# Attention kernel with a riding feed-forward: one DVE order, one ACT copy and one gate moved around the last head group

## The edit

On DVE, in slots LAST-2, LAST-1 and LAST (54, 55, 56), `ot_low(u + 1)` now comes before `turn_blocks(u + 3)`, and `add_y` of slot LAST-1 stands where it stands in the other slots, behind the turn. Before, the order was turn, `add_y`, `ot_low` in slots 54 and 56, and turn, `ot_low`, `add_y` in slot 55. On ACT, the high parts of the last output weights (heads 2 and 3 of the last group) are made ahead of the exponentials in slot LAST-1 and no longer behind them; the copy of `lb_rows` into `b_stack` moves in slot LAST from behind the exponentials to behind `store_pt`; and the exponential of row 0's gate comes ahead of `store_pt` in slot LAST+2. POOL's program is as it was: in slot LAST it is `b_low` (which waits for that copy), `pt_low(58)`, `power(0)`.

```diff
                 parts = output_parts(u)
-                if w == 0 or u == -1:
+                if w == 0 or u in (-1, LAST - 1):
                     for o_group, h in parts[:2]:
                         high_o(o_group, h)
                 if unit(u + 3):
                     exps(u + 3)
-                if u == LAST:
-                    act.wait_ge(lb_in, 16)
-                    copy(b_stack[0:STACK, :], lb_rows).then_inc(bsel_hi, 1)
                 if u == -1:
                     store_pt(1)
                     store_ot(0)
                     for o_group, h in parts[2:]:
                         high_o(o_group, h)
-                elif w:
+                elif w and u != LAST - 1:
                     for o_group, h in parts:
                         high_o(o_group, h)
...
                 if unit(u + 1) and u != -1:
                     store_ot(u + 1)
+                if u == LAST + 2:
+                    gate_exp(row)
...
                 if unit(u + 2) and u != -1 and not pt_early(u + 2):
                     store_pt(u + 2)
-                if row is not None:
+                if u == LAST:
+                    act.wait_ge(lb_in, 16)
+                    copy(b_stack[0:STACK, :], lb_rows).then_inc(bsel_hi, 1)
+                if row:
                     gate_exp(row)
...
                 if row is not None:
                     gate_logits(row)
+                if LAST - 2 <= u <= LAST:
+                    ot_low(u + 1)
                 if unit(u + 3):
                     turn_blocks(u + 3)
                 if u == -1:
                     pt_low(1)
-                if unit(u) and projects_first(u) and u != LAST - 1:
+                if unit(u) and projects_first(u):
                     add_y(u)
-                if unit(u + 1):
+                if unit(u + 1) and not LAST - 2 <= u <= LAST:
                     ot_low(u + 1)
-                if u == LAST - 1:
-                    add_y(u)
```

## The computation

```python
# x (8,128,512) as (2,256,512) pairs in the helper's shapes; 32 query heads, 8 key/value heads, head dim 128
x = x + attention(layernorm(x), ctx)          # per batch b of 8, 128 rows each
#   q = (ln(x) @ Wq + bq); k, v = split(ctx @ Wkv + bkv)
#   attn = softmax(q k^T * 128**-0.5); o = attn v; out = o @ Wo + bo
x = x + ffn(layernorm(x))
#   y = x @ W_base^T + b_base
#   z = x @ A[active]^T; alpha = softmax(log(prior + 1e-12) + router logits)   (4 active experts, rank 8)
#   y + 2 * sum_e alpha_e * (z_e @ B_e^T)
```

## Where the time went without the edit

| | us |
|---|---|
| median of 3 runs | 571.08 (570.77 to 571.44) |
| profiled execution's own time | 571.72 |
| its span in the profile | 569.9 |
| PE busy | 561.5 (99%) |
| DVE busy | 370.4 (65%) |
| ACT busy | 329.7 (58%) |
| POOL busy | 294.0 (52%) |
| PE share of the chain that ended last | 92% |

### Its profile

How to read it: one execution, slowest core, us unless ns; L and a number is a source line. 1 busy time by engine, 2 the same in 40 slices (tenths; PEclk the granted TensorE clock), 3 DMA queues, 4 the chain that set the end, 5 groups by cost and what they waited for, 6 DMA issues and landing times.

```text
span 569.9 us, 8998 instructions
## 1 busy us (share of the span) xinstructions
PE 561.5 (99%) x2802; PEld 472.5 (83%) x2802; DVE 370.4 (65%) x658; ACT 329.7 (58%) x982; POOL 294.0 (52%) x301
## 2 busy tenths in 40 slices
PE   8999999999999999999999999999999999989997
PEld 7888888888888888888888888888888888778886
DVE  3773130467786777667766777687667676888755
ACT  5345466575647665666656575646664765664522
POOL 2457597663775473627334652556263525473422
PEclk9999999999999999999999999999999999999999
DMA  8987847356544653564355444544554446332401
GB/s 279 349 212 200 271 131 258 87 151 201 153 113 112 180 160 86 148 167 141 83 149 173 135 117 137 171 113 112 154 148 124 118 111 173 105 91 66 123 37 56
DMA packets 78068, 84.01 MB, mean 147 GB/s; under 512 B 8447, under 2 KB 51455, under 8 KB 77765
## 3 DMA queue, kind: packets, MB, share of 16 engines
q1 hardware_dynamic: 77892, 83.16, 50.5%
q0 software_dynamic: 128, 0.27, 0.1%
HBM read 54.04 MB, written 29.36 MB: 146 GB/s over the span
## 4 chain that ended last, share of the span: by engine, by line
PE 92%; DVE 3%; ACT 2%; DMA 1%; issue 1%; SPq 0%; ACTq 0%
PE out_ps L1410 28%; PE score_ps L1382 9%; PE qx_ps L1318 5%; PE qx_ps L1320 5%; PE qx_ps L1319 5%; PE att_ps L1318 4%; PE att_ps L1319 4%; PE att_ps L1320 4%; PE qy_ps L1318 4%; PE qy_ps L1320 4%; PE qy_ps L1319 4%; PE score_ps L1318 2%; PE score_ps L1319 2%; PE score_ps L1320 2%; PE qy_ps L1480 2%; PE out_ps L1319 1%
## 5 line engine op out<-in xcount | busy, mean ns | idle before, releaser
L872 ACT ACTIVATE prob<-score_ps,neg_max 128x128 f32<-128x128 f32 x256 | 90.7, 367 | 128.3 <-DVE neg_max L1126 128.3
L591 POOL TENSOR_TENSOR wq_lo<-sum_q,wq_hi 128x256 fp32r<-128x256 f32 x64 | 53.2, 838 | 116.1 <-ACT wq_hi L775 116.1
L1410 PE MATMUL out_ps<-wo_hi,ot_hi 128*128 128x512 f32 x224 | 87.3, 390 | 0.6 <-DVE ot_lo L1152 0.6
L1410 PE MATMUL out_ps<-wo_hi,ot_lo 128*128 128x512 f32 x224 | 87.7, 392 | 0.0
L1410 PE MATMUL out_ps<-wo_lo,ot_hi 128*128 128x512 f32 x224 | 87.6, 391 | 0.0
L591 POOL TENSOR_TENSOR wq_lo<-raw_q,wq_hi 128x256 fp32r<-128x256 f32 x48 | 43.4, 913 | 34.8 <-ACT wq_hi L775 34.8
L885 ACT ACTIVATE ot_hi<-att_ps,bias_v 128x512 fp32r<-128x512 f32 x64 | 45.0, 703 | 19.8 <-PE att_ps L1320 19.8
L1152 DVE SCALAR_TENSOR_TENSOR ot_lo<-att_ps,bias_v,ot_hi 128x512 fp32r<-128x512 f32 x64 | 46.9, 733 | 12.1 <-ACT ot_hi L885 10.9
L1318 PE MATMUL qx_ps<-xn_hi,wq_hi 128*128 128x512 f32 x128 | 53.2, 415 | 0.0
L1062 DVE TENSOR_TENSOR pt_lo<-pt_raw,pt_hi 128x512 fp32r<-128x512 f32 x58 | 49.0, 844 | 5.2 <-ACT pt_hi L775 4.7
L872 ACT ACTIVATION_READ_ACCUMULATOR prob<-score_ps,neg_max 128x1 f32 x256 | 52.2, 204 | 0.0
(11 more groups left out here) (234 smaller groups left out, 1340.6 us busy)
## 6 DMA issues: line engine op xcount, KB each, us to landing
pt_kept<-turned SPq DMA_DIRECT2D x256, 64.0 KB, 1.8
pt_raw<-pt_kept SPq DMA_DIRECT2D x64, 256.0 KB, 2.6
raw_q<-in_wq SPq DMA_DIRECT2D x32, 256.0 KB, 3.6
raw_o<-in_wo SPq DMA_DIRECT2D x32, 256.0 KB, 3.4
v_kept<-vst SPq DMA_DIRECT2D x16, 256.0 KB, 4.2
k_kept<-kst SPq DMA_DIRECT2D x12, 256.0 KB, 3.5
ctx_raw<-in_ctx_t SPq DMA_DIRECT2D x8, 256.0 KB, 5.8
raw_v<-in_wv SPq DMA_DIRECT2D x8, 256.0 KB, 5.4
```

The source lines that it names most:

```text
L591: return nc.gpsimd.tensor_tensor(dst, a, b, ALU.subtract)
L872: last = nc.scalar.activation(prob[:, h, :], score_ps[:, par, h * P:(h + 1) * P], ACT.Exp, bias=neg_max[:, par, h:h + 1], accum_out=exp_su ...
L1410: ins = nc.tensor.matmul(project_bank(u)[:, :], s[:, par, cols], m, start=(h == 0 and i == 0), stop=(h == H - 1 and i == 2))
```

## Expected

The prediction took PE, busy for 99% of the span, as the bound; +0.95 us for the late transpose less 0.35 us for the sooner gate gave +0.6 us, so 571.6 us, range 570.7 to 572.5.

## Measured

Change in run time: +0.28%.

| | before | changed |
|---|---|---|
| median of 17 runs each, us | 570.78 (570.44 to 572.22) | 572.50 (571.47 to 575.97) |
| ratio, 95% interval | | 1.0028 (1.0017 to 1.0040) |
| profiled execution's own time, us | 571.72 | 572.39 |
| its span, us | 569.9 | 570.6 |
| PE busy, us | 561.5 | 561.3 |

The account below looks back on a forecast made before the run.

Parts of the forecast that it names:

- the right places: PE waits before projections 55, 56 and 57 (0.62, 0.56, 1.28 us) and 0.34 us for the gated low-rank product.
- the right sign: Whole kernel: slower, by a sum of +0.95 - 0.35 = +0.6 us.
- the case to which it had given 0.18: Whole kernel: slower by over 0.2%, chance 0.18.
- Nothing is gained by permuting turn, addition and ot_low in slots 54 and 55: DVE, slots 54 and 55: the three run back to back behind the normalisation; the last ends as before, within 0.1 us.
- idle help: ACT: the earlier output weights free an engine that was not what PE waited for; nothing gained.
- ot_low(57) stands idle 0.6 us for ot_hi(57): DVE, slot 56: free near 503.6, it waits until 504.18; projection 57 starts near 506.2 instead of 505.62, 0.6 us later.
- The late copy and the 0.6 us together cost 0.95 us, not one on top of the other: Copy near 504.65 delays POOL's power to 508.7, row 0's transpose to 509.5 from 508.53: about 0.95 us late, the 0.6 included.
- The sooner gate takes away 0.34 us: PE, gated low-rank product: the earlier gate removes its 0.34 us wait, perhaps a little of the addition behind; -0.35 in the sum.

## Afterwards

### Why the prediction was too small

The prediction named the right places and the right sign. It gave 571.6 us (0.5 us over a median of 571.08), a range of 570.7 to 572.5, and a chance of 0.75 that the time would change by less than 0.2%. Measured was 572.50 us, at the very top of that range, and a ratio of 1.0028 (1.0017 to 1.0040), 1.6 us: the case to which it had given 0.18.

The terms used below: unit u is projected by PE in slot u ("projection 57") when DVE has made `ot_low(57)`, the low part of its attention output, and has done `add_y(56)`, the addition of the projection before. The turn is DVE's 32x32 transpose of a unit's probabilities. `pt_hi` and `pt_low` are the high and low parts of the turned probabilities, made when two DMAs have brought them back. Row 0's transpose is the first work of the feed-forward on PE, and it needs row 0's `power` from POOL and its norm from DVE. The early weights are the high parts of the last output weights, which ACT now makes sooner. Times "from the LoRA transposes" are counted from PE's transposes of the LoRA weights in slot 55, since the work ahead of them ends up to 1.9 us earlier or later from trace to trace.

**The main cause.** PE is the bound, and in slots 56 and 57 it now waits more: projection 57 waits 2.05 us for DVE (1.28 before) and row 0's transpose waits 0.65 us (nothing before), while 0.34 us at the transpose of the gated low-rank product `za` is saved. From the LoRA transposes to the transpose of `za` in slot 59 the trace has 29.21 us against 28.11. Both the new DVE order and the late copy into `b_stack` have a part in it: with the DVE order put back the same stretch was 28.66 us, and with the copy put back 29.88 us, of which 1.39 us are a slower clock. On the kernel before, the late copy alone gave 28.42 us (ratio 1.0021). The DVE order alone gave 29.54 us and a ratio of 1.0034 (1.0022 to 1.0046), no less than the whole change: without the early weights it costs in slot 55 too.

**"Nothing is gained by permuting turn, addition and ot_low in slots 54 and 55".** Right for slot 54: 0.58 us of wait against 0.62. Right for slot 55 of the changed kernel as well (0.53 against 0.56), though only because the high parts of the last output weights were moved: with the DVE order alone, `ot_low(56)` stood idle 0.71 us for `ot_hi(56)`, which ACT makes behind those weights, and projection 56 waited 1.21 us. So the early weights were not idle help, as the prediction had it; they hide the cost of the order in that slot.

**"ot_low(57) stands idle 0.6 us for ot_hi(57)".** The size was right by luck; the cause in the changed kernel was another. With the new order in slots 54 and 56 alone it stood 0.62 us and projection 57 waited 0.68 us longer. In the changed kernel it did not stand at all; instead the normalisation before it was late, since `pt_low(57)` on DVE took 1.78 us in place of 0.69. The prediction took over the time at which DVE came free in the old trace and put such a delay at nothing. `pt_low(57)` reads two SBUF operands, and it began within a pair of POOL operations that also read SBUF and ended 0.54 us behind them. The early weights had brought this pair forward, by 1.8 us from the LoRA transposes. The Trainium skill, page "SBUF — State Buffer", section "Who interferes with whom", states that a VectorE instruction with two SBUF inputs contends with a GpSimd instruction that reads SBUF, that the port pair they share is an exclusive lock, and that issue order decides who blocks. The traces agree: DVE took 1.78 us where it began 0.06 us behind POOL's second operation; with the weights moved alone both began in the same hundredth of a microsecond, and there DVE took 0.68 us and POOL's pair 3.09 in place of 2.54. In the two traces with early weights and the new order DVE paid, in the two with early weights and the old order POOL did.

**"The late copy and the 0.6 us together cost 0.95 us, not one on top of the other".** This term was mis-sized. From the LoRA transposes to row 0's transpose the changed kernel has 19.45 us against 18.00 before: 1.45 us, and less 0.34 us at `za` that is the traced loss of 1.10. What was missed is a path from slot 55: its turn now goes out behind `ot_low(56)`, so the two DMAs of unit 58 are issued 0.63 us later, `pt_hi(58)` waited 0.71 us for them on ACT, and the copy stands behind `pt_hi(58)`. The copy began 14.78 us behind the LoRA transposes, where the prediction had it at 14.12. With the late copy alone it began at 14.09, and with the DVE order put back in the changed kernel at 14.15: the prediction was right for the old order. On POOL the low part of `b_stack`, `pt_low(58)` and row 0's power follow the copy in program order.

**"The sooner gate takes away 0.34 us".** The wait of 0.34 us went away, but it needs no sooner gate: it went away too with the late copy alone, where PE arrives 0.6 us later, and with the DVE order alone. It stayed, at 0.37 us, with the new order in slots 54 and 56 alone. No run moved the gate by itself, so what it is worth is not shown.

**What was not seen at all: the clock.** Eight of the changed kernel's 17 runs had a mean granted clock of 0.997, and none of 45 recorded runs of the kernel before. Those eight have a median of 572.95 us, the other nine 572.00. Against 570.78 before, the nine are 1.2 us slower, near the 1.10 us of the trace, and the eight are about 1.0 us slower still. In the one trace that caught it (the changed kernel with the copy put back) the granted clock fell to its 1.2 GHz level within a wait of 2.32 us in front of projection 57 and cost 1.39 us. Every altered kernel had some such runs, from 2 of 12 to 4 of 6. In the changed kernel itself no trace caught it, so that it falls at the same wait there is argued. The kernel with the DVE order put back, whose longest wait in those slots was 1.05 us, had it in 6 of 11 runs, and the place is open there. With the new order in slots 54 and 56 alone the four such runs were only 0.2 us slower in the median than the other seven.

**What stays open.** That the stretch accounts for the timed loss holds for the changed kernel (1.10 us against 1.2 at full clock) and for the DVE order alone (1.43 against 1.6), but not everywhere. At full clock the kernel with the late copy alone was timed 0.8 us slower than the kernel before, with a stretch 0.31 us longer; the changed kernel with the DVE order put back 1.0 against 0.55; with the copy put back 1.4 against 0.38 with the clock taken off; and with the early weights alone 0.7 us slower with a stretch 0.44 us shorter. There is one trace of each kernel, and what the other executions did in these slots, the collision above all, was not seen.

### What to carry to other kernels

When a consumer needs two results of one in-order engine, permuting the work in front of them changes only which comes last; moving the one that waits for another engine to the front adds that wait to everything behind it (0.62 us in slot 56, 0.71 us in slot 55, in the kernels where `ot_low` did wait). Ask too whether work made earlier now runs beside an operation of another engine that it can hold up: here `pt_low(57)` went from 0.69 to 1.78 us. Before moving an operation back, follow what stands behind it in each engine's program, here copy, `b_low`, `pt_low`, power and norm, and ask as well what its own inputs now wait for. Where PE is busy for 99%, a new gap can cost more than its length: here one of 2.32 us carried a clock step of 1.39 us, and the low clock showed only in part of the runs.

### What the runs showed of the hardware

- In a kernel that keeps PE busy for 98% of its span, the granted clock fell from 1.00 to 0.50 within a PE wait of 2.32 us and was back at 1.00 after about 3 us of full work; in another kernel a wait of 2.14 us and in the changed one 2.05 us were traced with the clock at 1.00 in those stretches. Matmuls of 512 columns followed each other by 0.43 us at the low level and 0.23 us at the full one.
- A DVE subtraction of two SBUF operands that began 0.06 us behind a like operation on POOL took 1.78 us (1.77 in a second trace). Where the two began within 0.01 us of each other it took 0.68 us, and POOL's pair of operations 3.09 in place of 2.54 us (3.08 in a second trace).
- The point some 490 us into a span came up to 1.9 us earlier or later in the traces of eight kernels with the same work up to there, so differences of half a per mille had to be read within a stretch.
